# Attention of a two-layer block: value pieces read out of PSUM by ScalarE, key low halves by VectorE, one semaphore each

### What does this kernel compute?

```python
x: (8, 100, 512)   ctx: (8, 722, 512)   16 heads of 32
q = split(layernorm(x) @ w_q + b_q);  k = split(ctx @ w_k + b_k);  v = split(ctx @ w_v + b_v)
scores = einsum('bhqd,bhkd->bhqk', q, k) / sqrt(32)      # layer 0: masked
attn = softmax(scores)
x = x + tanh(g) * (merge(einsum('bhqk,bhkd->bhqd', attn, v)) @ w_out + b_out)
# then the experts; the same again with the second layer's weights
```

### What was edited?

A value piece is no longer copied by VectorE (`tensor_copy`) but by ScalarE (`activation`, Copy), at the place in ScalarE's order where the high part of a key piece would be written. VectorE drops its value copies; it keeps the low parts of the keys. The one semaphore `piece_out`, counted by pieces in order, becomes two: `k_out` (VectorE) and `v_out` (ScalarE). TensorE waits on either or both (`pieces_out`). In half-turn 7, 9 and 10 of the loop this puts two value copies in ScalarE's order; in half-turn 10 both stand ahead of `next_high`, the splitting of the context.

```diff
-        piece_mm, piece_out = sem("piece_mm"), sem("piece_out")
+        piece_mm, k_out, v_out = sem("piece_mm"), sem("k_out"), sem("v_out")
...
+        def pieces_out(pe, b, n):
+
+            kinds = [x[0] for x in PIECES[:n]]
+            if "k" in kinds:
+                pe.wait_ge(k_out, b * (2 * DC) + kinds.count("k"))
+            if "v" in kinds:
+                pe.wait_ge(v_out, b * KC + kinds.count("v"))
+
         def bank_free(pe, what, b):
 
             if what == ("k", 0, 0):
-                pe.wait_ge(piece_out, b * NPIECE + NPIECE)
+                pieces_out(pe, b, NPIECE)
...
             ...
-                pe.wait_ge(piece_out, b * NPIECE + (NPIECE + piece_before(what)))
+                pieces_out(pe, b + 1, piece_before(what))
...
-        def piece_high(act, what, b):
-
-            if what[0] == "k":
+        def piece_high(act, what, b, p):
+
+            if what[0] == "v":
+                kc = what[1]
+                act.wait_ge(piece_mm, b * NPIECE + PIECES.index(what) + 1)
+                act.activation(v[p][0:keys_of(kc), kc, :], bank_of(what)[0:keys_of(kc), :], ACT.Copy).then_inc(v_out, 1)
+            else:
                 m, (k0, k1) = what[1], SEG[what[2]]
                 act.wait_ge(piece_mm, b * NPIECE + PIECES.index(what) + 1)
                 act.activation(kT[0][:, m, k0:k1], bank_of(what)[:, 0:k1 - k0], ACT.Identity,
...
                 dve.scalar_tensor_tensor(out=kT[1][:, m, k0:k1], in0=pk[:, 0:k1 - k0], scalar=bk[:, m:m + 1],
                                          in1=kT[0][:, m, k0:k1].bitcast(F32), op0=ALU.add, op1=ALU.subtract)\
-                    .then_inc(piece_out, 1)
-            else:
-                kc = what[1]
-                dve.wait_ge(piece_mm, b * NPIECE + PIECES.index(what) + 1)
-                dve.tensor_copy(v[p][0:keys_of(kc), kc, :], pk[0:keys_of(kc), :]).then_inc(piece_out, 1)
...
-                    pe.wait_ge(piece_out, b * NPIECE + (PIECES.index(("k", g, seg)) + 1))
+                    pe.wait_ge(k_out, b * (2 * DC) + (K_ORDER.index(("k", g, seg)) + 1))
...
-                    pe.wait_ge(piece_out, b * NPIECE + NPIECE)
+                    pe.wait_ge(v_out, b * KC + KC)
                     if g == 0:
                         pe.wait_ge(res_done, b + 1)
                     elif more:
                         read_out = {1: ("k", 1, 0), 2: ("v", 0), 3: ("v", 2)}[g]
-                        pe.wait_ge(piece_out, b * NPIECE + (NPIECE + PIECES.index(read_out) + 1))
+                        pieces_out(pe, b + 1, PIECES.index(read_out) + 1)
...
                 def outputs(b, more):
                     pe.wait_ge(ao_ready, b * NG + NG)
                     if more:
-                        pe.wait_ge(piece_out, b * NPIECE + (NPIECE + PIECES.index(("v", 4)) + 1))
+                        pieces_out(pe, b + 1, PIECES.index(("v", 4)) + 1)
...
-                        for what in pieces[:1]:
+                        for what in [w for w in pieces[:1] if w[0] == "k"]:
                             piece_rest(dve, what, b + 1, 1 - p)
...
-                        for what in pieces[1:]:
+                        for what in [w for w in pieces[1:] if w[0] == "k"]:
                             piece_rest(dve, what, b + 1, 1 - p)
                         if left == 2:
                             for part in {10: (0, 1), 11: (2,)}.get(h, ()):
...
                 exponents(0, 1, 0, range(HPC), True)
+                first_piece("v", 0)
                 turned(0, 0, 0)
+                first_piece("v", 1)
                 turned(0, 0, 1)
                 first_piece("k", 3, 0)
                 exponents(0, 1, 1, range(HPC), True)
                 shares(0, 1)
                 first_piece("k", 3, 1)
                 next_high(1, 0)
+                first_piece("v", 2)
                 turned(0, 0, 2)
+                first_piece("v", 3)
                 next_high(1, 1)
+                first_piece("v", 4)
+                first_piece("v", 5)
                 next_high(1, 2)
...
                             heads_out(b, h // 2 - 2)
                         elif pieces:
-                            piece_high(act, pieces[0], b + 1)
+                            piece_high(act, pieces[0], b + 1, 1 - p)
                         if active:
                             exponents(bb, g, seg, (2, 3))
                             if seg == 1:
                                 shares(bb, g)
                         if pieces and h % 2 == 0:
-                            piece_high(act, pieces[0], b + 1)
+                            piece_high(act, pieces[0], b + 1, 1 - p)
                         if h < NHALF + 2 or left:
                             turned(tb, tg, 2 * late)
                         for what in pieces[1:]:
-                            piece_high(act, what, b + 1)
+                            piece_high(act, what, b + 1, 1 - p)
                         if left == 2:
                             for part in {10: (0, 1), 11: (2,)}.get(h, ()):
                                 next_high(b + 2, part)
```

More of the change, by code:

```diff
@@ L340, in make_piece @@
             if first_batch and piece_before(what):
-                pe.wait_ge(piece_out, piece_before(what))
+                pieces_out(pe, 0, piece_before(what))
             end = SEG[what[2]][1] if what[0] == "k" else what[1] * P + keys_of(what[1])
@@ L372, in piece_rest @@
                                          in1=kT[0][:, m, k0:k1].bitcast(F32), op0=ALU.add, op1=ALU.subtract)\
-                    .then_inc(piece_out, 1)
-            else:
-                kc = what[1]
-                dve.wait_ge(piece_mm, b * NPIECE + PIECES.index(what) + 1)
-                dve.tensor_copy(v[p][0:keys_of(kc), kc, :], pk[0:keys_of(kc), :]).then_inc(piece_out, 1)
+                    .then_inc(k_out, 1)
         def split_high(act, part):
@@ L650, in _ @@
                 normalised(0, 1)
-                first_piece("v", 0)
                 normalised(0, 2)
                 normalised(0, 3)
-                first_piece("v", 1)
                 first_piece("k", 3, 0)
@@ L659, in _ @@
                 split_low(dve, 1, 0)
-                first_piece("v", 2)
                 factors(0, 1)
@@ L663, in _ @@
                 normalised(1, 1)
-                first_piece("v", 3)
                 split_low(dve, 1, 1)
-                first_piece("v", 4)
-                first_piece("v", 5)
                 split_low(dve, 1, 2)
@@ L741, in first_piece @@
                 def first_piece(*what):
-                    piece_high(act, what, 0)
+                    piece_high(act, what, 0, 0)
                 first_piece("k", 0, 0)
```

### Where does the old version spend its time?

The page is one execution under the profiler, slowest core; times in us unless marked ns, Lnnn a source line. Parts: engine busy times, 40 slices in busy tenths (PEclk is TensorE's granted clock), DMA queues, the critical chain, the costliest instruction groups (busy, mean ns, idle before and its releaser), DMA issues. The chain is left out here.

```text
span 2349.1 us, 39595 instructions
## 1 busy us (share of the span) xinstructions
PE 2122.6 (90%) x13354; PEld 1509.7 (64%) x13355; DVE 1277.4 (54%) x2792; ACT 1017.1 (43%) x2364; POOL 547.1 (23%) x544
## 2 busy tenths in 40 slices
PE   6999999989747999999859999999899879999995
PEld 4777777768723444444337777777688337777773
DVE  4677777767430222222266777777640117777775
ACT  2566666654200111111125666666643016665663
POOL 3000000003651455554420000000024002233231
PEclk9999999987978999999969999999879989999997
DMA  7010000011041999998541000000112036666552
GB/s 275 26 32 32 31 32 32 7 75 67 1 175 37 328 309 347 345 339 259 143 156 52 27 26 27 27 27 2 73 70 67 6 143 245 248 230 231 191 183 69
DMA packets 67469, 293.08 MB, mean 125 GB/s; under 512 B 11866, under 2 KB 12268, under 8 KB 48004
## 3 DMA queue, kind: packets, MB, share of 16 engines
q1 hardware_dynamic: 45812, 251.57, 28.8%
q0 software_dynamic: 21520, 39.68, 7.9%
HBM read 259.74 MB, written 37.24 MB: 126 GB/s over the span
## 5 line engine op out<-in xcount | busy, mean ns | idle before, releaser
L728 ACT ACTIVATE probs<-ps,less_max 100x360 f32<-100x360 f32 (+1 forms) x384 | 212.0, 561 | 162.7 <-DVE less_max L582 88.4
L1415 PE MATMUL pgu<-ring,xT 128*128 x560 | 266.9, 600 | 5.3 <-issue 2.3
L714 ACT ACTIVATE pTs<-pt 128x300 f32<-128x300 f32 x512 | 189.3, 425 | 124.7 <-PE pt L476 123.5
L1415 PEld LDWEIGHTS pgu<-ring,xT 128*128 128x128 f32 x560 | 100.3, 192 | 111.9 <-issue 111.8
L476 PE MATMUL pt<-ident,probs 100*128 100x100 f32 (+1 forms) x1152 | 136.4, 256 | 28.7 <-ACT pTs L714 26.7
L1772 DVE TENSOR_TENSOR ws_low<-w,ws_high 128x2048 fp32r<-128x2048 f32 x63 | 143.2, 2293 | 24.2 <-ACT ws_high L1703 24.2
L476 PEld LDWEIGHTS pt<-ident,probs 100*128 100x128 f32 (+1 forms) x1152 | 115.6, 140 | 59.0 <-issue 36.5
L1050 PE MATMUL pg<-wd,hT 128*128 128x512 f32 x224 | 104.1, 628 | 49.9 <-issue 32.4
L349 PE MATMUL po<-first 128*128 128x362 f32 (+1 forms) x768 | 146.1, 340 | 2.8 <-PEq L184 2.3
L353 PE MATMUL pp<-first 128*128 128x512 f32 x576 | 146.0, 402 | 2.3 <-DVE first L377 2.3
L349 PE MATMUL pp<-first 128*128 128x360 f32 (+1 forms) x768 | 143.8, 336 | 1.4 <-DVE kT_low L371 1.2
(11 more groups left out here) (264 smaller groups left out, 4179.9 us busy)
## 6 DMA issues: line engine op xcount, KB each, us to landing
ring<-in_l_ew SPq DMA_DIRECT2D x64, 1536.0 KB
w<-in_l_ew SPq DMA_DIRECT2D x64, 1024.0 KB, 7.6
xnT<-in_ctxT SPq DMA_DIRECT2D x14, 1444.0 KB, 6.8
first<-in_l_up SPq DMA_DIRECT2D x2, 4096.0 KB, 13.9
b<-in_l_eb SPq DMA_DIRECT2D x8, 1024.0 KB, 4.7
moe_sum<-zrow SPq DMA_DIRECT2D x3, 2048.0 KB, 15.3
moe<-moe_sum SPq DMA_DIRECT2D x24, 200.0 KB
wd<-in_l_down SPq DMA_DIRECT2D x2, 2048.0 KB, 9.1
```

The costliest lines, as they stand in the source:

```text
L714: act.activation(pTs[:, g % 2, j, 3 * half:3 * half + 3, :].rearrange("k c q -> k (c q)"), pt[:, half, 0:3 * S], ACT.Copy).then_inc(t_out, 1)
L728: act.activation(probs[g % 2 * HPC + j][:, k0:k1], ps[j][0:S, 0:k1 - k0], ACT.Exp, bias=less_max[:, g, seg, j:j + 1], scale=-1.0 if masked ...
L1415: last = pe.matmul(pgu[p][:, :], xT[p][:, c, :], wgu[c], start=c == 0, stop=c == DC - 1)
```

### How fast was the old version?

| | before |
|---|---|
| median of 3 runs | 2361.79 us |
| profiled execution: time, span | 2350.86 us, 2349.1 us |
| granted TensorE clock, mean | 0.948 |
| busy, whole span: PE, PEld | 2122.6 us (90%), 1509.7 us (64%) |
| busy, whole span: DVE, ACT, POOL | 1277.4 us (54%), 1017.1 us (43%), 547.1 us (23%) |

### What was predicted before the run?

TensorE was taken to bound the attention (busy 405.38 of 420 us in a stretch of layer 0). 2361.8 + 21 (12.6 and 8.4) = 2383 us, with some absorbed 2381 us; range 2363 to 2397.

### What happened to the run time?

The edit cost 0.89% of the run time.

The changed kernel takes 2378.18 us (median of 10 runs, 2371.55 to 2387.64); the kernel before, run beside it, takes 2358.27 us (10 runs, 2347.13 to 2367.11). The ratio is 1.0089 (95% interval 1.0067 to 1.0111): slower by 0.9%. The profiled execution has a span of 2381.1 us against 2349.1 us. Of that difference of 32 us the attention holds 20.4: from the first to the last of the eight residual additions, layer 0 takes 398.17 us (155.75 to 553.92) against 388.20 us before, and layer 1 takes 398.10 us against 387.65 us. The other 11.6 us lie outside those stretches: 15.7 us more between them, mostly in the experts, which the change does not touch, 4.5 us less behind the second, and 0.3 us more ahead of the first.

What follows compares the result with a forecast made beforehand.

Steps and rivals of the forecast that it cites:

- The worst is half-turn 10: the split waits for the last piece, TensorE is released about 1.0 us later, 12 times.: Half-turn 10, six batches in each of two layers: ScalarE splits only after copying the last piece; 12 x 1.05 = 12.6 us.
- Value copies ahead of the turned weights push the weighted values by 0.3 us, 28 times: 8.4 us.: Ends of half-turns 7 and 9, seven batches of two layers: value copies delay weighted values; 28 x 0.3 = 8.4 us.
- What VectorE saves stands in no wait of TensorE.: Attention: VectorE's saving of 0.69 us per value piece gains nothing; its copy fits into idle time or behind ScalarE's shares.
- the opposite outcome: Twelve half-turns: lighter VectorE removes 1.14 us waits, ScalarE's copies hide; about 2350 us; faster by over 0.5%: 0.08.

### Why the direction was right, and which terms were not

**Main cause of the outcome.** The change makes the kernel 0.9% slower (2378.18 against 2358.27 us) because in half-turn 10 ScalarE copies the last of a batch's six value pieces *before* it splits the context of a later batch. (A half-turn is one of the eight stretches, 4 to 11, in which a batch is worked.) The split, and all that stands behind it in ScalarE's and VectorE's order, then comes about 1 us later, and twelve half-turns grow by that: 12 us. Behind the longer idle time of TensorE its clock fell in six of them: 6 us more. With that one copy alone on ScalarE the kernel took 2376.5 us; with the other five alone on ScalarE, 2360.4 us, beside 2360.3 us of the kernel before; and with all six on ScalarE but the last one placed behind the split, 2339.4 us. The two semaphores and ScalarE's added 48 us are not the cause; the other five copies add 4.6 us by the half-turns, which the times do not resolve.

**"The worst is half-turn 10: the split waits for the last piece, TensorE is released about 1.0 us later, 12 times."** Right in place, mechanism and size. The batch runs 3.95 us later in the kernel after (the copy of its last piece starts at 327.34, before at 323.39); with that taken off, the second high part ends at 325.9 (forecast 326.1) and the low parts at 327.3, as forecast. Half-turn 11 went from 6.61 to 7.60 us where the clock stayed up. The copy on ScalarE took 0.60 us (0.65 was assumed). The idle time has changed its place: before, TensorE waited 1.14 us behind the outputs; after, it waits 1.79 us ahead of them and 0.30 us behind, 2.09 - 1.14 = 0.95 us more.

**"Value copies ahead of the turned weights push the weighted values by 0.3 us, 28 times: 8.4 us."** Right mechanism, size twice too large: half-turn 8 grew by 0.18 us and half-turn 10 by 0.15 us, 14 x 0.33 = 4.6 us. The pair at the end of half-turn 9 in the kernel after shows why:

```profile
318.32 0.68 PE L484 MATMUL pt<-ident,first 100*128 100x100 f32 x6
318.52 0.60 ACT L370 ACTIVATE first<-pp 128x512 f32<-128x512 f32 x1 [0.93 <-PE pp L361]
...
319.01 0.73 ACT L716 ACTIVATE pTs<-pt 128x300 f32<-128x300 f32 x2
...
319.79 1.24 PE L503 MATMUL po<-pTs,v 128*32 128x100 f32 x48
```

The same place in the kernel before, in the next batch:

```profile
372.62 0.68 PE L476 MATMUL pt<-ident,first 100*128 100x100 f32 x6
```

There the turned weights follow at 373.14 and the weighted values at 373.93.

In the kernel after the copy starts 0.20 us after the transposes and runs while they run, in time that ScalarE spent waiting for them before. The turned weights start 0.69 us after the transposes, against 0.52 us before, so the copy pushes them by 0.17 us and not by 0.3. From the start of the transposes to the weighted values it is 319.79 - 318.32 = 1.47 us; before, it was 373.93 - 372.62 = 1.31 us.

**A term that the prediction lacked: TensorE's clock.** It put nothing down for the outputs. In 6 of 12 such half-turns the granted clock fell to 0.50 (1.2 GHz) behind the idle 1.79 us, and the half-turn took 8.8 us instead of 7.6. The half-turn 4 behind each fall was 0.17 us shorter (7.42 us instead of 7.58 in layer 0), so a fall cost about 1.04 us, and six of them 6 us. With the idle time filled by two spare matmuls none of the twelve half-turns took 8.8 us, and the kernel took 2374.3 us.

The sum by terms is 12 x 1.0 + 4.6 + 6 = 23 us for the whole kernel, beside 19.9 us between the medians (15.8 to 26.2 by the interval of the ratio). The attention stretches of the profiled pair, from the first to the last residual addition of each layer, hold ten of the twelve half-turns 11, twelve of the fourteen pairs of half-turns 8 and 10, and all six falls: 10 x 1.0 + 12 x 0.33 + 6 = 20 us, and they measure 20.4 us. That the forecast of 2381 us came so close to 2378 us is in part luck: a missing term of 6 us stood against one that was 3.8 us too large.

**"What VectorE saves stands in no wait of TensorE."** This step was wrong. In the kernel before, VectorE's copy of the last value piece stood on the chain: it waited for that piece until 323.39, the low parts followed at 324.00, the maxima at 326.27, and at the end stood TensorE's 1.14 us of idle time. In the changed kernel the saving was real but hidden, since the low parts now waited for ScalarE. With no copy on VectorE and the split early, the low parts start while the last piece is still being multiplied, half-turn 11 falls to 5.28 us, the length it has in a batch with nothing to split (5.29 us), and the kernel takes 2339.4 us, ratio 0.9933 (0.9907 to 0.9959). The prediction also named the opposite outcome, about 2350 us, because a lighter VectorE starts the maxima early enough to remove the waits of 1.14 us. That was sound in its mechanism; the order in which the change put ScalarE's work kept it away. Whether VectorE's copy placed behind its own low parts would have given the same relief without ScalarE was not run.

### What carries over to other kernels?

When work moves to another engine, look at what it now stands in front of in that engine's order, not at the engine's load: a copy of 0.6 us that must wait for a late matmul holds back everything written behind it. Put work whose inputs are ready early ahead of work whose input comes late; here that one exchange turned +0.9% into -0.7%. And give an idle gap of TensorE a second price: here the matmuls behind a gap of 1.79 us ran at half clock in six cases of twelve, which cost about 1 us each.

### What did the runs show of the hardware?

- A TensorE idle time of 1.79 us was followed by a clock of 0.50 in 6 of 12 cases and by no fall in the others, at equal idle time and equal work around it; outputs of 3.60 us took 4.9 to 5.3 us. With 0.27 us left of the gap, in the kernel with spare matmuls, none of twelve fell. The Trainium skill, "TensorE: Matmul & The Clock Gate", section "What's actually happening", tells of a gate with two states, 1.2 and 2.4 GHz, which follows TensorE's activity on a free-running time base that the kernel does not set. That the same gap cost clock in one batch and not in the next fits with such a time base; what decided it in a given batch is not shown.
- A copy of 128 x 512 float32 from PSUM to SBUF took 0.597 us on ScalarE (median) and 0.692 us on VectorE. The Trainium skill, "VectorE: DVE Perf Modes", section "Specifications", says that ScalarE sits closer to PSUM and VectorE closer to SBUF. The shorter copy on ScalarE fits with the first; no run here tells the time of the read from that of the write.
- The next activation started 0.49 us after the start of a 0.60 us copy on ScalarE, so there its cost in the order was less than its duration.
